# Issuing the copies that spread the values from ScalarE instead of SyncE

### Which function is being tuned?

```python
def local_attention(q, k, v):
    bq, bk, bv = (t.reshape(b, h, nw, w, d) for t in (q, k, v))
    def look(t):
        p = jnp.pad(t, ((0, 0), (0, 0), (1, 0), (0, 0), (0, 0)))
        return jnp.concatenate([p[:, :, :nw], p[:, :, 1:]], axis=3)
    bk2, bv2 = (look(bk), look(bv))
    ...
    sim = jnp.einsum('bhwie,bhwje->bhwij', bq, bk2) * QK_SCALE
    sim = jnp.where(mask, -jnp.finfo(sim.dtype).max, sim)
    attn = jax.nn.softmax(sim, -1)
    out = jnp.einsum('bhwij,bhwje->bhwie', attn, bv2)
    ...
for i in range(DEPTH):
    x = attn_layer(shift_tokens(x), Wqkv[i], q_scale[i], k_scale[i], Wo[i]) + x
    x = ffn_layer(shift_tokens(x), ln_g[i], ln_b[i], W1[i], b1[i], W2[i], b2[i]) + x
```

### What does the change do?

`spread_v` is taken out of SyncE's program and called in ScalarE's, right behind `copy_v` of the same step. The function is unchanged: on ScalarE too it waits for the copy to be complete and for the product of two steps back, and then issues ten (eight) DMAs. The weight loads stay with SyncE.

```diff
@@ layers_sp @@
                 if b == 3:
                     load_out(e, ly + 1)
-                spread_v(e, k)
@@ layers_act @@
                 guess_stat(e, n - 1)
                 exp_scores(e, n - 2)
                 copy_v(e, n - 2)
+                spread_v(e, n - 2)
                 square_rows(e, n, 1)
                 copy_k(e, n - 1)
                 square_x(e, n - 3)
```

### What did one profiled run look like?

One profiled execution on the slowest core, in us unless ns is written; L12 is line 12 of the kernel. 1 busy time (PEld: TensorE's weight loads), 2 busy tenths in 40 slices (PEclk: granted clock), 3 DMA queues, 4 the chain that ended last, 5 costly groups with the idle time before them and its releaser, 6 DMA issues.

```text
span 715.0 us, 24827 instructions; the slowest of 8 cores (704.2 to 715.0 us)
## 1 busy us (share of the span) xinstructions
PE 652.8 (91%) x10110; PEld 511.6 (72%) x10110; DVE 532.1 (74%) x1057; ACT 473.9 (66%) x862; POOL 487.3 (68%) x498
## 2 busy tenths in 40 slices
PE   6789999999999988479999999999999999999775
PEld 4467888888988764247777777777777777777664
DVE  3589888888874321787887888888888888889842
ACT  3666666666644213348877878888788877877674
POOL 2487567777764132689788977898788789877720
PEclk9999999999999768899999999999999999999997
DMA  8500000000000001023343344333333353432130
GB/s 234 189 2 2 2 4 3 3 3 3 3 3 6 1 1 30 1 53 101 110 125 103 97 113 127 92 91 90 117 91 104 88 136 96 113 107 65 50 82 9
DMA packets 23441, 47.36 MB, mean 66 GB/s; under 512 B 4896, under 2 KB 6560, under 8 KB 23328
## 3 DMA queue, kind: packets, MB, share of 16 engines
q1 hardware_dynamic: 23328, 45.77, 22.8%
HBM read 21.11 MB, written 0.26 MB: 30 GB/s over the span
## 4 chain that ended last, share of the span: by engine, by line
PE 58%; POOL 12%; issue 11%; ACT 9%; DVE 7%; DMA 1%; SPq 1%; DVEq 0%; POOLq 0%; ACTq 0%
PE banks L170 53%; PE banks L180 5%; POOL arena L1482 3%; ACT arena L1255 2%; POOL arena L1489 2%; POOL arena L1495 2%; POOL arena L1508 2%; DVE arena L790 1%; DVE arena L1359 1%; POOL arena L1466 1%; ACT arena L1284 1%; ACT arena L1248 1%; ACT arena L1306 1%; DMA arena<-in_c_mats 1%; POOL arena L1463 1%
## 5 line engine op out<-in xcount | busy, mean ns | idle before, releaser
L170 PE MATMUL banks<-arena 64*32 64x64 f32 (+6 forms) x9262 | 555.7, 256 | 37.3 <-DMA arena<-in_c_mats 5.5
L170 PEld LDWEIGHTS banks<-arena 64*64 64x64 f32 (+3 forms) x9262 | 418.2, 136 | 138.8 <-issue 69.6
L180 PE MATMUL banks<-arena 128*128 128x128 f32 x848 | 121.9, 281 | 22.5 <-POOL arena L1489 9.5
L180 PEld LDWEIGHTS banks<-arena 128*128 128x128 f32 x848 | 97.0, 143 | 61.9 <-issue 23.6
L1482 POOL TENSOR_TENSOR arena<-arena 128x1024 f32<-128x1024 f32 x48 | 113.5, 2369 | 35.5 <-DVE arena L1348 21.4
L1489 POOL TENSOR_TENSOR arena<-arena 128x1024 f32<-128x1024 f32 x48 | 90.3, 1902 | 31.0 <-DVE arena L273 31.0
L1248 ACT ACTIVATE arena<-banks 128x1024 f32<-128x1024 f32 x48 | 49.2, 1025 | 67.1 <-PE banks L170 67.1
L1348 DVE TENSOR_TENSOR arena<-banks,arena 128x1024 f32<-128x1024 f32 x48 | 58.5, 1220 | 36.3 <-ACT arena L1248 36.3
L790 DVE SCALAR_TENSOR_TENSOR arena<-banks,arena 128x128 f32<-128x128 f32 x192 | 64.2, 343 | 23.4 <-ACT arena L705 16.3
L902 POOL TENSOR_TENSOR arena<-arena 128x128 f32<-128x128 f32 x96 | 47.8, 509 | 33.9 <-DVE arena L790 33.4
L1359 DVE TENSOR_TENSOR arena<-banks,arena 128x512 f32<-128x512 f32 x96 | 61.4, 681 | 4.1 <-ACT arena L1248 4.1
(11 more groups left out here) (105 smaller groups left out, 691.6 us busy)
## 6 DMA issues: line engine op xcount, KB each, us to landing
arena<-arena SPq DMA_DIRECT2D x144, 128.0 KB, 2.4
arena<-in_Wqkv SPq DMA_DIRECT2D x18, 512.0 KB, 3.6
arena<-arena SPq DMA_DIRECT2D x84, 64.0 KB, 2.1
arena<-in_rest SPq DMA_DIRECT2D x6, 537.5 KB, 6.2
arena<-in_Wo SPq DMA_DIRECT2D x6, 512.0 KB, 3.4
arena<-in_w_all SPq DMA_DIRECT2D x3, 512.0 KB, 8.4
arena<-in_Wg SPq DMA_DIRECT2D x1, 768.0 KB, 11.7
arena<-in_Wo SPq DMA_DIRECT2D x1, 768.0 KB, 12.2
```

What stands on the lines that cost most here:

```text
L170: return e.matmul(o, lhsT, rhs, start=start, stop=stop, skip_group_check=True)
L180: return e.transpose(o, i, mat["ident"][0:n, 0:n])
```

### What were the times without the change?

| | |
|---|---|
| median of 3 runs | 724.66 us (713.98 to 727.47) |
| the profiled execution's own time | 717.06 us |
| its span, slowest of 8 cores | 715.0 us (704.2 to 715.0) |
| TensorE busy | 652.8 us, 91% of the span |
| VectorE busy | 532.1 us, 74% |
| GpSimd busy | 487.3 us, 68% |
| ScalarE busy | 473.9 us, 66% |
| hardware DMA queue q1 | 23328 packets, 45.77 MB, 22.8% of 16 engines |
| chain that ended last | PE 58%, POOL 12%, issue 11%, ACT 9%, DVE 7% |
| copies within SBUF, issued by SyncE | 144 of 128 KB (2.4 us to landing), 84 of 64 KB (2.1 us) |

### What was predicted before the run?

TensorE bounds the kernel before, ScalarE after the change. 228 issues at 0.59 us are 135 us, less 60 us of filled waits leaves 75; 725 + 76 gives 801 us, range 778 to 830 in 8 of 10 cases.

### Faster or slower?

The kernel takes 832.87 us (831.94 to 834.66, 4 runs) against 721.45 us before (713.98 to 727.47, 4 runs): 111 us more by the medians. It is slower, as forecast, but by 111 to 116 us instead of 76, and the time lies above the range. The profiled execution's span grew from 715.0 to 830.9 us, also by 116 us.

What follows compares the result with a forecast made beforehand.

Steps and rivals of the forecast that it cites:

- That TensorE set the pace and ScalarE had too little slack: Layer stage, 370 to 410 us: TensorE busy 39.57 of 40 us, ScalarE 32.33, leaving ScalarE about 3 us slack a step.
- That an issue costs ScalarE what it costs SyncE, 0.59 us: Behind ScalarE's copy of the values: 228 issues at 0.59 us, as on SyncE, take 135 us.
- Less the 60 us of waits that they fill, 75 us remain: ScalarE's waits for TensorE before the squares, 60.0 us, get filled by issuing; of 135 us, 75 us remain as loss.
- less clock as a risk above its range: Idle TensorE might be granted less clock; this case lies above 830 us and has no size in the sum.
- That a step of 17.4 us grows to 20.6: Layer stage, between starts of the key rows' square: a step goes from 17.4 to about 20.6 us, bounded by ScalarE.
- The start of the sum, 725 us: Whole kernel before the change: taken as 725 us, to which the predicted loss of 76 us was added.
- The other side, an issue of 0.2 us: Ten issues of some 0.2 us fit into ScalarE's 2.1 to 2.6 us wait: about 725 us; chance within 2% 0.06.

### Why the direction was right and the size wrong

The main cause of the loss, 111 us by the medians and 116 us between the profiled executions, is the time in which ScalarE issues the copies: 152 us. It did nothing else in that time, and it had only 60 us of waiting there to give. The direction was forecast rightly from this; the size came out too small because one term of the sum was short by 17 us and another, new waits of 28 us, was put at nothing.

- **That TensorE set the pace and ScalarE had too little slack: right.** The prediction said that ten issues don't fit into the 2.1 to 2.6 us in which ScalarE waited for TensorE. With three of the ten issues of a step moved to ScalarE, the kernel took 721.9 us, 1.006 times before; with five, 766.4 us; with all ten, 832.9 us. With the copies issued by SyncE as before, and ScalarE merely kept busy for 5.3 us at the same place, it took 790.3 us, 73 more than the 717.1 of the kernel before beside it. The transfers land as they did, 2.4 and 2.1 us after their issue.
- **That an issue costs ScalarE what it costs SyncE, 0.59 us: nearly.** Single issues took 0.61 to 0.62 us. With the gaps, ten took 6.44 us ahead of the next operation, and over the kernel ScalarE stood 152 us in issues, where the prediction summed 135. This term was 17 us short, some 4 us of it because the sum took 0.59 us an issue, though ten with their gaps had been read as 6.1 us.
- **"Less the 60 us of waits that they fill, 75 us remain": this step failed.** The credit itself was right, as those waits of ScalarE for TensorE before the squares went from 60.0 to 2.0 us. What the sum lacked were new waits later in the same step. ScalarE now waits 20.8 us instead of 0.7 for transposes on TensorE, 10.9 instead of 6.2 for a root on GpSimd, and 3.2 us before the copy of the queries: 28 us more. TensorE waits for ScalarE's copy of the keys, 83 us over the layers instead of 1. In one step it idled 3.8 us for it, its granted clock fell to 0.50 (1.2 GHz), and 17 transposes took 3.92 us instead of 2.31. The prediction named less clock as a risk above its range, but left it out of the sum. With extra products in that idle time the clock stayed at 1.00 and an undisturbed step took 20.67 us instead of 21.63, and the 20.8 us of waiting fell to 9.5: so about half of it is the clock, and the rest is there at full clock too. The whole kernel gained only 9 us (823.7), among other things since issues in other steps took longer (158 us in all instead of 152). What lengthened them stays open.
- **That a step of 17.4 us grows to 20.6: short.** 17.4 was one of the longer steps; the mean was 16.4. It became 21.3, so it grew by 4.9 us and not by 3.2. The sum didn't rest on the length of a step.
- **The start of the sum, 725 us: too high, by luck on the helpful side.** It was the median of three runs; in later runs the kernel before took 717. From 717 the same sum would have ended near 792 us, 41 below the measured 833, instead of 32. The prediction also wrote 76 where its terms give 75.
- **The other side, an issue of 0.2 us, did not occur:** most single ones took 0.61 to 0.62 us.

In short: 75 us, plus 17 for dearer issues, 2 for waits that were not filled and 28 for new waits, is 122; other waits of 8 us vanished, which leaves 114, and the two profiled executions differ by 116.

### What carries over to other kernels?

An engine's DMA issues are work that its busy share doesn't show: count them at their duration in the queue's rows, and put them only where the engine waits for longer than they last; three of 0.6 to 0.9 us each cost 4 to 5 us in the whole kernel here, ten cost 116. Whether the ten would be cheaper at another place of ScalarE's program, or split over several places, was not run. A credit for waits that are filled holds only at that place; when the engine becomes the one that others wait for, new waits appear further on, and here TensorE, after 3.8 us of idling, came back at a granted clock of 0.50. The Trainium skill, DMA: Bandwidth & Descriptors, section "Issuing engines are not separate DMA queues", says that issuing from several engines saves only the sequencer's time, "which is usually small relative to the DMA itself". Here one issue was 0.6 us against 2.4 us to landing, but ten in a row were 6.3 us, and that was what decided.

### What did the hardware show that was not expected?

Two engines that issue at once slow each other: five issues on each took 3.77 us on SyncE and 4.11 us on ScalarE (0.75 and 0.82 us each), where most single issues of one engine alone took about 0.6. Ten issues thus took 4.1 us from both and 6.3 us from one. The copies also landed later, 3.1 to 3.7 us after their issue against 2.1 to 2.4. The Trainium skill, DMA: Bandwidth & Descriptors, section "Queues, rings and completion order", says that the queues of SyncE and ScalarE have no DMA engines and no descriptor generator of their own. The slower issues and the later landings agree with that; which shared part slowed them, no run shows.
